# A three-block transformer layer on 8 cores: bias in one fp32r pass, eight pairs of expert outputs weighed by ScalarE and added by GpSimd, more idle matmuls at the start, and a new order

## The chip, the cores and the metric

The kernel runs on all 8 cores of one Trainium2 chip. Each core takes one of the 8 sequences (1024 tokens of 128 features) and a copy of all weights; the cores don't talk to each other. The metric is device time in microseconds (us) of the slowest core. A core has five engines that run their own instruction streams in order and meet through semaphores: TensorE (PE, with its weight loads PEld), VectorE (DVE), ScalarE (ACT), GpSimd (POOL) and SyncE (SP), which here only issues DMAs.

## The reference, cut to what matters

```python
def ffn(x, gate_w, gate_b, w1, b1, w2, b2):     # 8 experts, 128 -> 128 -> 128, top 2
    scores = x @ gate_w + gate_b
    topk_s, topk_i = top_k(scores, 2)
    comb = zeros_like(scores).at[rows, topk_i].add(topk_s)
    h = maximum(einsum('nd,edh->neh', x, w1) + b1, 0.0)
    eo = einsum('neh,ehd->ned', h, w2) + b2
    return einsum('ne,ned->nd', comb, eo)

def attn(x, ...):                               # a recurrence over the tokens
    x_sh = x shifted by one token
    key, value, rec = mixes of x and x_sh;  rec = sigmoid(rec)
    k, v, r = key @ Wk.T, value @ Wv.T, rec @ Wr.T
    a = e1 * a + e2 * v;  b = e1 * b + e2       # along the tokens, e1 and e2 from k
    return (a / b * r) @ Wo.T + bo

x = x + 0.5 * ffn(layernorm(x))
x = x + attn(layernorm(x))
x = x + 0.5 * ffn(layernorm(x))
```

All experts are computed for every token, and the weight of an expert that isn't among the best two is zero.

## The kernel before, in words

A core's 1024 tokens are four units of 256 tokens (two tiles of 128). The steps carry a unit number, `stat0.2` is the statistics of the first layernorm for unit 2; the expert steps carry a pair number j from 0 to 31: `f, u, p = split(j)` is the block (0 or 1), the unit and the pair of experts. So pairs 0 to 3 are unit 0 of the first expert block, 16 to 19 unit 0 of the second.

What runs when is set by one list written out in the file, `ORDER`. Each engine walks it and takes the steps that are its own, so the list gives the order on every engine, and an engine that waits holds up all its later steps.

A unit goes through: `stat`, `mom` (DVE), `rstd` (POOL: variance plus epsilon, power of -0.5, then the shift -mean*rstd, one instruction per tile), `norm` (ACT, scale and bias from per-token columns), `yT` (PE transpose into PSUM), `hi` (ACT copy, rounded to fp32r), `lo` (DVE, the rest). `score` gives the gate, `sc`, `best`, `comb` (DVE) the two weights per token. An expert pair is `up` (six fp32r matmuls of 256 columns: hi*hi, hi*lo, lo*hi for two experts, into one of three Z banks), `relu` (ACT, two instructions of 128x256), `down` (four fp32 matmuls of 128 columns, each two PE instructions, into one of two O banks) and `sum` (DVE, four instructions: output times weight plus running sum). The first `sum` of a unit starts from `xb`, the residual plus the weighted second bias. That comes over `cT` (two PE transposes of the 8 weights per token), `cC` (ACT copy), `bias` (two fp32 matmuls with 8 rows, four PE instructions, into the bank SM) and `xb` (DVE).

The attention block of a unit follows when its four sums are there: `x1b` (POOL), `statL` to `y2`, `diff` (POOL), `mix` (DVE), `kv` (PE), `dec` (ACT), the two scans and the reciprocals (DVE), `wkv` (POOL), `r`, `wkvr`, `o`, and `x2` (DVE), from which the second expert block starts. The scans of a unit start from the last column of the unit before.

At the start PE runs nine fp32 matmuls of an identity matrix (18 instructions) whose result nobody reads, and five more behind the first transpose. Results leave tile by tile (`store`, SP), the last ones behind the last `sum`. Parts of the file that these settings switch off (`early`, `straight`, `cbW`) issue nothing.

Of the kernel before, what the change touches and what calls it, by code (L numbers as in the profile page):

```python
# [13 lines left out]
UNIT = 256  # L14
# [15 lines left out]

STRAIGHT = ((0, 0, 0, 0), (0, 0, 0, 0))
# [3 lines left out]
stat0.0 mom0.0 rstd0.0 gatew.0 vectors.0 norm0.0 yT0.0 stat0.1 hi0.0 mom0.1 w1hi.0 lo0.0 rstd0.1 w1hi.1 w1lo.0  # L38
score0.0 w1lo.1 up.0 sc0.0 norm0.1 best0.0 up.1 stat0.2 w1hi.3 comb0.0 yT0.1 relu.0 w1lo.3 cT0.0 stat0.3 up.3 hi0.1
mom0.2 relu.1 mom0.3 rstd0.2 down.0 lo0.1 cC0.0 w1hi.2 down.1 rstd0.3 relu.3 w1lo.2 bias0.0 norm0.2 up.6 xb0.0  # L40
norm0.3 sum.0 up.2 relu.6 score0.1 wrh.0 sum.1 down.3 relu.2 sc0.1 yT0.2 best0.1 down.2 comb0.1 hi0.2 lo0.2 up.4
sum.2 up.5 relu.4 sum.3 rsum.0 relu.5 cT0.1 yT0.3 rsumC.0 x1b.0 statL.0 down.4 cC0.1 momL.0 hi0.3 rstdL.0 bias0.1
lo0.3 down.5 xb0.1 sum.4 normL.0 up.7 score0.2 sum.5 relu.7 y2T.0 down.6 sc0.2 y2.0 best0.2 diffP.0 comb0.2 score0.3
sum.6 up.8 mix_v.0 down.7 relu.8 mix_k.0 sc0.3 kv.0 mix_r.0 sum.7 tanh.0 down.8 dec.0 best0.3 x1b.1 statL.1 up.11
comb0.3 momL.1 cT0.2 up.9 rstdL.1 relu.11 ev.0 scanB.0 up.12 cC0.2 scanA.0 relu.9 r.0 rcp1.0 bias0.2 normL.1 up.13
rcp0.0 relu.12 up.10 xb0.2 relu.13 wkvP.0 y2T.1 sum.8 down.9 y2.1 relu.10 wkvr.0 diffP.1 up.15 sum.9 cT0.3 o.0
relu.15 mix_k.1 down.10 mix_v.1 cC0.3 x2.0 mix_r.1 down.11 stat1.0 tanh.1 sum.10 kv.1 mom1.0 bias0.3 sum.11 rstd1.0
dec.1 down.12 xb0.3 statL.2 x1b.2 down.13 sum.12 norm1.0 up.14 scanB.1 down.15 momL.2 relu.14 sum.13 rstdL.2 yT1.0
rcp1.1 down.14 hi1.0 normL.2 ev.1 lo1.0 r.1 scanA.1 up.19 rcp0.1 score1.0 relu.19 y2T.2 sum.14 wkvP.1 up.18 y2.2
sc1.0 up.17 diffP.2 relu.18 wkvr.1 best1.0 up.16 mix_k.2 relu.17 mix_v.2 o.1 sum.15 relu.16 kv.2 x2.1 x1b.3 down.16  # L50
comb1.0 dec.2 statL.3 cT1.0 mix_r.2 down.17 stat1.1 cC1.0 momL.3 mom1.1 tanh.2 rstdL.3 bias1.0 scanB.2 xb1.0 ev.2
rstd1.1 normL.3 sum.16 r.2 y2T.3 scanA.2 down.18 norm1.1 sum.17 y2.3 diffP.3 yT1.1 rcp1.2 down.19 hi1.1 lo1.1 rcp0.2
score1.1 up.21 sum.18 wkvP.2 up.20 relu.21 mix_v.3 up.22 wkvr.2 relu.20 mix_k.3 o.2 sum.19 relu.22 kv.3 x2.2 store.0
sc1.1 down.20 dec.3 stat1.2 best1.1 down.21 mom1.2 comb1.1 rstd1.2 mix_r.3 cT1.1 scanB.3 up.23 tanh.3 cC1.1 ev.3
# [15 lines left out]
def macaron_kernel(nc, x, packed, w1, w2, b2, att_w, out):  # L70
# [6 lines left out]
    order = parse(ORDER)  # L77

# [19 lines left out]
    def halves_inverted(u):  # L98
# [859 lines left out]
```

## Time and profile before

| | |
|---|---|
| median of the runs | 99.47 us (99.29, 99.47, 100.06) |
| profiled execution, its time | 99.3 us |
| its span on the slowest core (core 6) | 97.5 us |
| spans of the eight cores | 95.4 to 97.5 us |
| mean granted TensorE clock, slowest core | 0.964 |
| busy on the slowest core: PE, PEld, DVE, ACT, POOL | 85.9, 77.9, 77.3, 52.4, 27.7 us |

The span runs from the first to the last instruction of one core. The time of the execution is 1.8 us longer than the longest span. PE's busy time counts matmuls up to their modelled ends; how close matmuls follow each other is read from their starts or from the chain of work.

### The profile page before, as it was taken

The page shows a single profiled execution, that of the slowest core. Times are in us where ns is not written, and L with a number is a line of the kernel's source. Part 1 is how long each engine was busy: PE and PEld are TensorE (multiplying, and loading weights), DVE is VectorE, ACT ScalarE, POOL GpSimd, SP SyncE. Part 2 cuts the span into 40 slices and gives each one's busy share as a digit, 9 for nine tenths or more (in the row PEclk, how much of TensorE's full clock was granted, in tenths as well). Part 3 has the DMA queues.
Part 4 walks back from the last instruction along what each step waited for, and adds up shares of the span by engine and source line. Part 5 has one row for each costly group of instructions (what it writes and reads, how often), then busy time and mean ns, then how long its engine had stood idle before and what let it go on. Part 6 is the DMA issues. An engine that isn't in the chain of part 4 may idle for free. (4 is left out here: it accounts for less than half of the span.)

```text
span 97.5 us, 2044 instructions; the slowest of 8 cores (95.4 to 97.5 us)
## 1 busy us (share of the span) xinstructions
PE 85.9 (88%) x622; PEld 77.9 (80%) x622; DVE 77.3 (79%) x309; ACT 52.4 (54%) x134; POOL 27.7 (28%) x74
## 2 busy tenths in 40 slices
PE   3936899997998999999899968899979999999950
PEld 3935789996997989979799846899849997997840
DVE  0405664987799997999999999699989595797981
ACT  6034596844435999466559835248666445361300
POOL 5142457004320544025523285230603050000000
PEclk9999999999999999999999997599995799999999
DMA  1489300000000000000000000001000001000001
GB/s 49 116 137 370 116 0 0 0 10 0 0 0 0 3 7 0 0 0 3 3 7 0 0 0 0 0 0 55 5 0 0 3 0 54 0 7 27 27 0 54
DMA packets 3130, 2.57 MB, mean 26 GB/s; under 512 B 296, under 2 KB 2736, under 8 KB 3120
## 3 DMA queue, kind: packets, MB, share of 16 engines
q1 hardware_dynamic: 2704, 2.23, 7.7%
q10 hardware_dynamic: 416, 0.21, 1.2%
q8 instruction: 5, 0.08, 0.3%
q14 instruction: 5, 0.04, 0.1%
HBM read 1.92 MB, written 0.52 MB: 25 GB/s over the span
## 5 line engine op out<-in xcount | busy, mean ns | idle before, releaser
L891 PE MATMUL O<-w_f,H 128*128 128x128 f32 x256 | 35.4, 286 | 1.2 <-DVE X L696 1.0
L522 ACT ACTIVATE H<-Z,pack 128x256 f32<-128x256 f32 x64 | 26.0, 470 | 18.9 <-PE Z L850 18.8
L891 PEld LDWEIGHTS O<-w_f,H 128*128 128x128 f32 x256 | 32.1, 198 | 3.4 <-issue 2.6
L846 PE MATMUL Z<-y_hi,w_hi 128*128 128x256 f32 x64 | 20.4, 319 | 0.8 <-ACT y_hi L507 0.6
L850 PE MATMUL Z<-y_lo,w_hi 128*128 128x256 f32 x64 | 18.7, 292 | 0.0
L847 PE MATMUL Z<-y_hi,w_lo 128*128 128x256 f32 x64 | 18.5, 290 | 0.0
L696 DVE SCALAR_TENSOR_TENSOR OUT<-O,comb,OUT 128x128 f32<-128x128 f32 x56 | 16.5, 342 | 0.8
L696 DVE SCALAR_TENSOR_TENSOR X<-O,comb,X 128x128 f32<-128x128 f32 x56 | 15.7, 340 | 0.7 <-PE O L891 0.5
L846 PEld LDWEIGHTS Z<-y_hi,w_hi 128*128 128x128 f32 x64 | 12.6, 197 | 1.7 <-ACT y_hi L507 0.8
L850 PEld LDWEIGHTS Z<-y_lo,w_hi 128*128 128x128 f32 x64 | 12.6, 197 | 0.2 <-DVE y_lo L617 0.2
L847 PEld LDWEIGHTS Z<-y_hi,w_lo 128*128 128x128 f32 x64 | 12.7, 198 | 0.0
L500 ACT ACTIVATE Y<-X,shift,rstd 128x128 f32<-128x128 f32 x16 | 7.0, 485 | 9.2 <-POOL shift L448 9.2
L590 DVE BATCH_NORM_STATS2 st<-X 128x6 f32<-128x128 f32 x16 | 3.9, 283 | 6.1 <-DMA X<-x 6.0
L442 POOL TENSOR_SCALAR var_eps<-mv 128x2 f32<-128x2 f32 x8 | 1.8, 228 | 20.2 <-DVE mv L599 20.1
L744 DVE RECIPROCAL rcp<-B_ 128x128 f32<-128x128 f32 x8 | 7.4, 930 | 0.0
L444 POOL TENSOR_TENSOR rstd<-var_eps,minus_half 128x2 f32<-128x2 f32 x8 | 5.9, 742 | 0.7
L659 DVE TENSOR_TENSOR XB<-SM,X 128x256 f32<-128x256 f32 x8 | 3.3, 407 | 3.6 <-PE SM L871 3.6
L463 POOL TENSOR_TENSOR X1B<-X,pack 128x256 f32<-128x256 f32 x4 | 2.6, 640 | 12.3 <-DVE X L696 12.3
L500 ACT ACTIVATE Y_L<-X,shift_L,rstd_L 128x128 f32<-128x128 f32 x8 | 3.5, 485 | 4.6 <-POOL shift_L L448 4.6
L871 PE MATMUL SM<-b_f,combT 8*128 8x128 f32 x32 | 5.6, 295 | 0.0
L476 POOL TENSOR_TENSOR wkv<-A_,rcp 128x256 f32<-128x256 f32 x4 | 3.0, 739 | 8.8 <-DVE rcp L744 8.8
L799 PE MATMUL TR<-ident,Y 128*128 128x128 f32 x16 | 3.6, 307 | 2.1 <-ACT Y L500 1.8
(83 smaller groups left out, 129.2 us busy)
## 6 DMA issues: line engine op xcount, KB each, us to landing
w_f<-w SPq DMA_DIRECT2D x1, 512.0 KB, 7.7
out<-OUT SPq DMA_DIRECT2D x8, 64.0 KB, 1.5
X<-x SPq DMA_DIRECT2D x3, 128.0 KB, 6.2
w_f<-w SPq DMA_DIRECT2D x2, 128.0 KB, 4.7
w_f<-w SPq DMA_DIRECT2D x1, 256.0 KB, 6.6
att_T<-att_w SPq DMA_DIRECT2D x1, 256.0 KB, 6.4
X<-x ACTq DMA_DIRECT2D x1, 128.0 KB, 6.7
pack<-packed ACTq DMA_DIRECT2D x1, 78.5 KB, 2.8
```

The costliest lines, as they stand in the source:

```text
L444: nc.gpsimd.tensor_tensor(rstd[k][:, here(u)], var_eps[k][:, here(u)], minus_half[:], ALU.pow).then_inc(rstd_made[k], 1)
L500: last = nc.scalar.activation(Y[k][:, n], LN[k][:, n], ACT.Identity, bias=shift[k][:, n:n + 1], scale=rstd[k][:, n:n + 1])
L522: last = nc.scalar.activation(h_slot(j)[:, toks(k)], z_bank(j)[:, toks(k)], ACT.Relu, bias=b1_col[:, e:e + 1])
L590: last = nc.vector.bn_stats(st[k][:, n], LN[k][:, n])
L696: nc.vector.scalar_tensor_tensor(out=dst[:, t], in0=o_bank("down", j)[:, k * UNIT + c * P:k * UNIT + (c + 1) * P], scalar=comb[f][:, t, e: ...
L744: nc.vector.reciprocal(rcp[:, n], B_[:, n]).then_inc(rcp_made, 1)
L799: last = nc.tensor.transpose(TR[:, c * P:(c + 1) * P], Y[k][:, n], ident[:])
L846: nc.tensor.matmul(z, w1_hi[:, e], y_hi[f][:, toks(u)], start=True, stop=False)
L847: nc.tensor.matmul(z, w1_lo[:, e], y_hi[f][:, toks(u)], start=False, stop=False)
L850: last = nc.tensor.matmul(z, w1_hi[:, e], y_lo[f][:, toks(u)], start=False, stop=True)
L871: last = nc.tensor.matmul(SM[:, c * P:(c + 1) * P], combT[f][:, u, c * P:(c + 1) * P], b2_f[:], start=True, stop=True)
L891: last = nc.tensor.matmul(o_bank("down", j)[:, at:at + P], h_slot(j)[:, at:at + P], w2_f[:, PAIR * p + k], start=True, stop=True)
```

## The change

1. **Bias.** The weights per token of both tiles are split into two fp32r parts and laid side by side as three blocks (high, low, high) of 16 columns in `comb_split` (128x128, zeros elsewhere). One transpose, one ACT copy of 128x128 and one fp32r matmul of 256 columns with a block matrix `b2_split` (high, high, low) take the place of two transposes, a copy of 8x256 and two fp32 matmuls. POOL makes the split (`cs`, two instructions, ahead of `cT`). The block matrix comes over a DMA of 48 KB on ACT's queue instead of 4 KB on SP's, and is split once by ACT (`b2hi`) and DVE (`b2lo`).
2. **Weighing.** For the pairs 5, 8, 9, 12, 13, 16, 20 and 24 (eight `wa` steps stand in the order and in `SCALED`) there is no `sum`. ACT copies the four outputs with the weight as scale (`wa`), POOL adds the two experts (`fold`) and adds that to the residual (`join`), and `xb` of that unit starts from there.
3. **Layernorm.** `norm` of four of the twelve units (`norm0.0`, `norm0.3`, `norm1.3`, `normL.0`) goes from ACT to DVE, one instruction per tile, and needs no shift there. For the other eight, DVE negates the mean (`neg`, a small instruction), and POOL makes the shift of both tiles in one instruction in place of two.
4. **Start.** The idle matmuls are now 9, 2, 1, 5 and 2, each group behind a further step of unit 0 (identity, x landed, statistics, moments, rstd), all ahead of the first transpose, and 3 behind it: 22 in place of 14, 44 PE instructions in place of 28.
5. **End.** The last pair's second tile is written to the bank AT, and its first two sums may start when the first tile is done.
6. `diff.0` and `wkv.0` go from POOL to DVE, `r` waits on `ev` alone, and the order is new throughout. Code of the settings that were off is removed.

```diff
-WARM_UP = 9
-KEEP_WARM = 5
+BUSY = {'ident': 9, 'x': 2, 'stats': 1, 'moments': 5, 'rstd': 2, 'turn': 3}
+SCALED = (((), (1,), (0, 1), (0, 1)), ((0,), (0,), (0,), ()))
-NORM_ON_ACT = [('0', 0), ('0', 1), ('0', 2), ('0', 3), ('1', 0), ('1', 1), ('1', 2), ('1', 3), ('L', 0), ('L', 1), ('L', 2), ('L', 3)]
+NORM_ON_ACT = [('0', 1), ('0', 2), ('1', 0), ('1', 1), ('1', 2), ('L', 1), ('L', 2), ('L', 3)]
 ORDER = """
...
+zero.1 zero.0 stat0.0 mom0.0 rstd0.0 vectors.0 gatew.0 norm0.0 w1hi.0 yT0.0 w1lo.0 hi0.0 lo0.0 up.0 w1hi.1 score0.0
...
+stat1.0 join.12 down.14 momL.2 mom1.0 negL.2 neg1.0 cC0.3 mix_r.1 rstd1.0 wa.13 bias0.3 scanB.1 ev.1 tanh.1 down.15
+rcp1.1 fold.13 norm1.0 join.13 rcp0.1 yT1.0 r.1 hi1.0 rstdL.2 xb0.3 lo1.0 up.19 scanA.1 normL.2 sum.14 up.16 wkvP.1
...
+sc1.0 relu.17 best1.0 stat1.1 down.16 dec.2 comb1.0 mom1.1 cs1.0 statL.3 down.17 neg1.1 mix_r.2 rstd1.1 momL.3 wa.16
+cT1.0 scanB.2 ev.2 norm1.1 rcp0.2 fold.16 down.18 cC1.0 join.16 negL.3 tanh.2 yT1.1 rcp1.2 bias1.0 r.2 hi1.1 rstdL.3
...
+cT1.1 up.23 dec.3 mom1.2 fold.20 sum.19 down.21 join.20 neg1.2 store.0 cC1.1 scanB.3 rstd1.2 tanh.3 bias1.1 down.22
...
+x2.3 store.1 down.25 cC1.2 stat1.3 relu.27 join.24 mom1.3 bias1.2 down.26 rstd1.3 xb1.2 sum.25 norm1.3 sum.26 yT1.3
...
         def o_emptied(j):
+            if scaled(j):
+                return scaled_made, nth("wa", j)
+            return sum_step[split(j)[0]], sums(j) + PAIR * TILES
...
         # POOL, rsqrt
-                        for t in tiles(u):
-                            last = nc.gpsimd.tensor_scalar(shift[k][:, t:t + 1], mv[k][:, t, 0:1], rstd[k][:, t:t + 1], -1.0, ALU.mult, ALU.mult)
+                        nc.gpsimd.tensor_tensor(shift[k][:, here(u)], neg_mean[k][:, here(u)], rstd[k][:, here(u)], ALU.mult)...
+            def split_weights(f):
+                    pool.wait_ge(comb_made[f], nth(f"comb{f}", u))
+                    nc.gpsimd.tensor_copy(parts[:, 0:SPLITS:2], comb[f][:, here(u), 0:E].unsqueeze(1).to_broadcast([P, 2, TILES, E]))...
+                    nc.gpsimd.tensor_tensor(parts[:, 1], comb[f][:, here(u), 0:E], parts[:, 0].bitcast(F32), ALU.subtract)...
+            def fold_pair(j):
+                pool.wait_ge(scaled_made, nth("wa", j))
+                nc.gpsimd.tensor_tensor(fold[:, n % S_RING], S[:, n % S_RING, 0:UNIT], S[:, n % S_RING, UNIT:2 * UNIT], ALU.add)...
+            def join_pair(j):
+                nc.gpsimd.tensor_tensor(flat(XA[f][:, here(u)]), flat(onto[:, here(u)]), fold[:, s_slot(j)], ALU.add)...
...
         # ACT
+            act.wait_ge(b2_zeroed, 1)
+            act.dma_start(b2_f[0:SPLITS * TILES * E], b2).then_inc(b2_in, 16)
+            def scale_outputs(j):
+                act.wait_ge(comb_made[f], nth(f"comb{f}", u))
+                act.wait_ge(down_done, nth("down", j))
+                for k in range(PAIR):
+                    for c in range(TILES):
+                        last = nc.scalar.activation(S[:, n % S_RING, at:at + P], o_bank(j)[:, at:at + P], ACT.Copy,
+                                                    scale=comb[f][:, u * TILES + c, e:e + 1])
+                last.then_inc(scaled_made, 1)
...
         # DVE, add_bias
+                    if joined(f, u):
+                        onto = XA[f]
+                        dve.wait_ge(join_made, nth("join", joined(f, u)[-1]))
...
         # PE
+            pe.wait_ge(ident_made, 1)
+            keep_busy(BUSY["ident"])
+            pe.wait_ge(x_in[0], 16)
+            keep_busy(BUSY["x"])
+            pe.wait_ge(stats["0"], 1)
+            keep_busy(BUSY["stats"])
+            pe.wait_ge(moments["0"], 1)
+            keep_busy(BUSY["moments"])
+            pe.wait_ge(rstd_made["0"], 1)
+            keep_busy(BUSY["rstd"])
...
-                    for c, n in enumerate(tiles(u)):
-                        last = nc.tensor.transpose(SM[0:E, c * P:(c + 1) * P], comb[f][:, n, 0:E], ident[:])
+                    nc.tensor.transpose(SM[:, 0:P], comb_split[f][:, u].bitcast(F32), ident[:]).then_inc(sm_full, 1)
...
-                    for c in range(TILES):
-                        last = nc.tensor.matmul(SM[:, c * P:(c + 1) * P], combT[f][:, u, c * P:(c + 1) * P], b2_f[:], start=True, stop=True)
+                    nc.tensor.matmul(SM[:, 0:UNIT], combT[f][:, u], b2_split[:].rearrange("k c d -> k (c d)"),
+                                     start=True, stop=True).then_inc(sm_full, 1)
```

## Rows read from the trace of the kernel before

**Rows 1.** The page's part 1: busy time of each engine on core 6.

```profile
PE 85.9 (88%) x622; PEld 77.9 (80%) x622; DVE 77.3 (79%) x309; ACT 52.4 (54%) x134; POOL 27.7 (28%) x74
```

**Rows 2.** The chain that ended last, core 6: start, duration in us, engine, tile, line.

```profile
56.51 1.02 POOL rstd_L L444
...
72.35 0.38 PE Z L846
...
80.84 0.22 PE SM L823 x2
...
82.60 0.64 PE SM L871 x4
...
83.55 0.12 PE Z L847
```

**Rows 3.** Span and mean granted TensorE clock, core by core.

```profile
core 3: 97.5 us, clock 0.981
core 4: 95.5 us, clock 0.994
core 5: 95.7 us, clock 0.960
core 6: 97.5 us, clock 0.964
core 7: 95.4 us, clock 1.000
```

**Rows 4.** Stretches of core 3: PE, PEld, DVE, ACT, POOL busy, clock, DMA.

```profile
10.00:20.00 10.00, 9.79 (x67) 8.97 (x68) 6.16 (x30) 7.45 (x20) 4.32 (x11) 0.83 0.02 7
```

**Rows 5.** Stretches of core 5, the same columns.

```profile
70.00:80.00 10.00, 9.46 (x63) 8.83 (x64) 7.89 (x33) 5.37 (x14) 2.16 (x5) 0.83 0.02 7
```

**Rows 6.** Timeline of VectorE, core 6: start, us, line, operation, count.

```profile
33.40 0.68 DVE L736 TENSOR_TENSOR_SCAN B_<-e 128x256 f32<-128x256 f32 x1
...
53.06 1.12 DVE L696 SCALAR_TENSOR_TENSOR X<-O,comb,X 128x128 f32<-128x128 f32 x4
```

**Rows 7.** Groups by line, core 6: busy us, mean ns, idle before and its releaser.

```profile
L522 ACT ACTIVATE H<-Z,pack 128x256 f32<-128x256 f32 x64 | 26.0, 470 | 18.9 <-PE Z L850 18.8
...
L500 ACT ACTIVATE Y<-X,shift,rstd 128x128 f32<-128x128 f32 x16 | 7.0, 485 | 9.2 <-POOL shift L448 9.2
...
L448 POOL TENSOR_SCALAR shift<-mv,rstd 128x1 f32<-128x1 f32 x16 | 4.3, 288 | 0.8
...
L463 POOL TENSOR_TENSOR X1B<-X,pack 128x256 f32<-128x256 f32 x4 | 2.6, 640 | 12.3 <-DVE X L696 12.3
...
L749 DVE TENSOR_SCALAR r_half_w<-att_T 128x128 f32<-128x128 f32 x1 | 0.2, 214 | 0.0
```

**Rows 8.** Timeline of core 7 at the start, PE.

```profile
1.61 4.21 PE L792 MATMUL O<-ident 128*128 128x128 f32 x18 [1.61 <-POOL ident L431]
6.86 0.69 PE L799 MATMUL TR<-ident,Y 128*128 128x128 f32 x2 [1.04 <-ACT Y L500]
7.34 2.34 PE L803 MATMUL O<-ident 128*128 128x128 f32 x10
...
10.11 0.37 PE L846 MATMUL Z<-y_hi,w_hi 128*128 128x256 f32 x1
```

**Rows 9.** Timeline of core 4 at the start, PE.

```profile
7.22 1.28 PE L803 MATMUL O<-ident 128*128 128x128 f32 x10
...
8.78 0.36 PE L846 MATMUL Z<-y_hi,w_hi 128*128 128x256 f32 x1
```

**Rows 10.** Timeline of core 7 at the end, VectorE and PE.

```profile
88.89 4.55 DVE L696 SCALAR_TENSOR_TENSOR OUT<-O,comb,OUT 128x128 f32<-128x128 f32 x14
...
89.64 2.36 PE L891 MATMUL O<-w_f,H 128*128 128x128 f32 x16
```

**Rows 11.** Timeline of GpSimd, core 6.

```profile
24.05 0.71 POOL L444 TENSOR_TENSOR rstd_L<-var_eps_L,minus_half 128x2 f32<-128x2 f32 x1
...
33.57 1.01 POOL L444 TENSOR_TENSOR rstd_L<-var_eps_L,minus_half 128x2 f32<-128x2 f32 x1
```

More of the change, by code:

```diff
@@ L18 @@
 MAX8 = 8
+SPLITS = 3
 PAIR = 2
@@ L40 @@
[L40 to L54, printed above, removed]
@@ new lines @@
+hi0.1 rsumC.0 neg0.2 cC0.0 lo0.1 relu.2 rstd0.2 norm0.3 bias0.0 up.6 xb0.0 sum.0 score0.1 relu.6 up.5 norm0.2 sc0.1
+down.2 sum.1 relu.5 up.7 best0.1 sum.2 down.3 relu.7 comb0.1 up.4 sum.3 cs0.1 yT0.2 relu.4 down.5 x1b.0 statL.0
+hi0.2 cT0.1 momL.0 down.4 lo0.2 cC0.1 rstdL.0 wa.5 up.10 normL.0 score0.2 relu.10 fold.5 up.8 sc0.2 join.5 best0.2
+y2T.0 comb0.2 relu.8 bias0.1 down.6 cs0.2 xb0.1 y2.0 sum.4 up.9 up.11 relu.9 sum.6 down.8 relu.11 diff.0 down.7
+mix_k.0 wa.8 mix_v.0 yT0.3 mix_r.0 kv.0 hi0.3 sum.7 fold.8 down.9 join.8 dec.0 statL.1 x1b.1 cT0.2 down.10 momL.1
@@ new lines @@
+negL.1 lo0.3 rstdL.1 wa.9 scanB.0 up.13 ev.0 tanh.0 rcp1.0 down.11 fold.9 cC0.2 relu.13 rcp0.0 join.9 bias0.2 up.14
+normL.1 xb0.2 r.0 relu.14 scanA.0 up.12 sum.10 score0.3 relu.12 y2T.1 up.15 sc0.3 y2.1 wkv.0 down.12 diffP.1 best0.3
+wkvr.0 relu.15 comb0.3 mix_k.1 o.0 cs0.3 wa.12 mix_v.1 sum.11 kv.1 fold.12 cT0.3 x2.0 down.13 dec.1 x1b.2 statL.2
+stat1.0 join.12 down.14 momL.2 mom1.0 negL.2 neg1.0 cC0.3 mix_r.1 rstd1.0 wa.13 bias0.3 scanB.1 ev.1 tanh.1 down.15
+rcp1.1 fold.13 norm1.0 join.13 rcp0.1 yT1.0 r.1 hi1.0 rstdL.2 xb0.3 lo1.0 up.19 scanA.1 normL.2 sum.14 up.16 wkvP.1
@@ L60 @@
+store.2 cC1.3 relu.30 bias1.3 down.29 xb1.3 sum.28 up.31 relu.31 sum.29 down.30 sum.30 down.31 sum.31 store.3
 """
@@ L77, in macaron_kernel, with scaled, summed, joined @@
     order = parse(ORDER)
+    LAST = 2 * UNITS * PAIRS - 1
     def split(j):
         return j // (UNITS * PAIRS), j // PAIRS % UNITS, j % PAIRS
-    def early(f, u):
-        return STYLE[f][u] == "early"
-    def straight(j):
+    def scaled(j):
         f, u, p = split(j)
-        return early(f, u) and p < STRAIGHT[f][u]
+        return p in SCALED[f][u]
+    def summed(f, u):
+        return [j for j in range((f * UNITS + u) * PAIRS, (f * UNITS + u + 1) * PAIRS) if not scaled(j)]
+    def joined(f, u):
+        return [i for s, i in order if s == "join" and i // PAIRS == f * UNITS + u]
     def nth(name, i):
@@ L445, in step @@
                     if (k, u) in NORM_ON_ACT:
+                        mine = [n for s, n in order if s == f"rstd{k}" and (k, n) in NORM_ON_ACT]
+                        pool.wait_ge(neg_made[k], nth(f"neg{k}", u))
                         pool.wait_ge(rstd_made[k], n)
-                        for t in tiles(u):
-                            last = nc.gpsimd.tensor_scalar(shift[k][:, t:t + 1], mv[k][:, t, 0:1], rstd[k][:, t:t + 1], -1.0, ALU.mult, ALU.mult)
-                        last.then_inc(shift_made[k], 1)
@@ L801, in step @@
                     if name == "yT0" and u == 0:
-                        for _ in range(KEEP_WARM):
-                            nc.tensor.matmul(O[0][:, 0:P], ident[:], ident[:], start=True, stop=True)
+                        keep_busy(BUSY["turn"])
                 return step
@@ L940 @@
     att_w = np.stack([np.asarray(w).T for w in (L0_attn_Wk, L0_attn_Wv, L0_attn_Wr, L0_attn_Wo)], axis=1)
+    E, b2 = L0_ffn_b2.shape[0], np.asarray(L0_ffn_b2)[::-1]
+    b2_rows = np.zeros((SPLITS, TILES, E, TILES, P), b2.dtype)
+    for c in range(TILES):
+        b2_rows[:, c, :, c] = b2
     repeated = {
```

329 lines of the change are left out of this document (142 added, 187 removed).

## The prediction, made before the changed kernel ran

> **What bounds the kernel now.** I read the busy times first, then the chain that ended last, then the cores against each other. In the busy times [rows 1] two engines stand close together near the top: PE with 85.9 us and DVE with 77.3 of a span of 97.5, while ACT has 52.4 and POOL 27.7. So work that goes from the first two to the last two can shorten the run, if the order keeps its shape.
>
> The chain [rows 2] shows two stretches. From about 48 to 72 us it runs over DVE, broken by the layernorm's detour over POOL (the 1.02 us row at 56.51 is one such piece). From 72.35 to the last sums it is PE, matmul behind matmul. Here one also reads what a PE instruction costs on the path, free of the modelled ends: 0.12 us for an fp32r pass of 256 columns, 0.64 for the four instructions of a bias, 0.22 for the two transposes of `cT`.
>
> The cores run the same program, so they are experiments already made [rows 3]. Core 3 had the half clock for a third of the stretch from 10 to 20 us (granted 0.83 [rows 4]): 0.17 x 10 = 1.7 us of PE's time lost, and it ended 2.1 us behind core 7, which lost none. Early on, then, PE's time counts in full. Core 5 lost the same 1.7 us between 70 and 80 [rows 5] and more before, and ended only 0.3 behind core 7. So in the middle PE has slack, and something else sets the pace, which by the chain is DVE and the detour over POOL.
>
> **The change part by part.** The sum is made against the profiled execution, 99.3 us, which is 97.5 of span and 1.8 around it; the median of the runs, 99.47, is 0.2 above it.
>
> *Bias.* Per unit four PE instructions at 0.64 become one fp32r pass of 256 columns. The trace has it with other operands, 0.12. Two transposes at 0.22 become one at 0.11. That is 0.52 + 0.11 = 0.63 per unit, and 8 x 0.63 = 5.1 us less on PE. Ahead of it stand two small instructions more on POOL (`cs`), by the shift's row 0.29 each [rows 7], 0.58 together. The way from `comb` to `xb` is thus as long as before (0.58 more, 0.63 less), and what that engine has queued ahead of `cs` comes on top.
>
> *Weighing.* Each of the eight pairs takes four DVE instructions away, 1.12 us in a row [rows 6], together 9.0. DVE gets eight instructions of `norm` (the 128x128 tensor-scalar at 0.214 [rows 7], 1.7), eight `neg` and `b2lo` (at most 0.214 each, 1.9), and `diff.0` and `wkv.0` (not on DVE in this trace; between nothing and POOL's 0.64, I take the latter, 1.3). Net 9.0 - 4.9 = 4.1 us less. Where it falls matters. Up to 40 us the pairs 5, 8 and 9 leave (3.4) and nearly all additions come (4 of the 4.9), so nothing is gained there. Between 40 and 75 us the pairs 12, 13, 16 and 20 leave (4.5), against five `neg` (1.0): 3.5 us less in the stretch where DVE is on the chain.
>
> ACT gets 32 copies of 128x128 with a per-token scale. No row shows one. A relu with a per-token bias on twice the width takes 26.0 / 64 = 0.41 in a row [rows 7], a norm on the same width but with two columns 0.44 (7.0 / 16). The bounds are nothing and 0.44; I take 0.41, so 1.6 per pair and 13.0 in all, against 3.5 for eight norms that leave: 62 us of busy time. While ACT makes these 1.6 us, `relu`, `hi` and `norm` behind them wait; the cover is that ACT sat 18.9 us waiting for `up` before its relus [rows 7]. If it is gone, a pair costs up to 1.6.
>
> POOL gets 16 additions of 128x256, 0.64 each by the one that it makes already [rows 7], 10.2 us; 16 instructions of `cs`, 4.6; it loses 16 of the 24 single shifts (4.6) and two steps at 0.64. About 37 us of 97: no bound by its sum. But `rstd` is on the chain, and in the new order six of the `rstd` steps (L.1, 1.0, L.2, L.3, 1.2, 1.3) stand behind a `fold` and a `join`, which wait for `wa`, which waits for `down`. The cost per place lies between a gain of 0.29 (one shift instruction less, nothing in the way) and 1.6 + 2 x 0.64 = 2.9. I take one addition in the way less the shift, 0.35, so 2.1 for six, as the adds fit POOL's waits for DVE; for ACT's part I add 0.3.
>
> `xb` waits for the last `join`, and the unit's two or three sums wait for `xb`, which keeps two O banks full; PE covers that with `up` steps of 0.71 us (six passes at 0.12), which need no O bank.
>
> *Start.* 38 instructions without result now stand ahead of the first transpose, not 18. At the pace of the first 18 (4.21 us, 0.23 each [rows 8]) they end at 10.3 us; with the last 20 at core 4's pace (0.13 each [rows 9]) at 8.4. The transpose began at 6.86 [rows 8], so it comes 1.5 to 3.5 us later. Behind it stand six, not ten, and the first `up` starts at about 9.5 in the good case and 12.2 in the bad one, against 8.78 on core 4 and 10.11 on core 7 [rows 8, 9]. That `norm0.0` on DVE is ready some 0.9 us earlier is thus lost. But core 4 was 1.3 us ahead here and ended 0.1 us behind core 7 [rows 3]: a start between 8.8 and 10.1 is worth nothing. I take 0, with 2.1 for the bad case. The larger bias DMA (48 KB) and its issue on ACT's queue fall before ACT's first norm: 0.
>
> *End.* The last pair's two halves in two banks let the last sums start half a `down` (0.55 us) earlier. But DVE runs 14 sums from 88.89 to 93.44 without a hole, while PE ends its last two pairs at 92.0 [rows 10]: the sums of the pair before fill that time. I take 0, at best 0.6.
>
> *Sum.* First 40 us: PE's four biases, 4 x 0.63 = 2.5, of which I count 2.0, as the first one lies where PE still waits for data. Middle: DVE's 3.5. From 72 us on: PE's last two biases, 1.3. Together 6.8 less; against it 2.4 of new waits. 99.3 - 6.8 + 2.4 = 94.9 us.
>
> **A rule that speaks against it.** The same power instruction of `rstd` took 0.71 us at 24.05 and 1.01 at 33.57 [rows 11], the second time beside a scan, which reads two operands from SBUF [rows 6]. In the Trainium skill, "GPSIMD Engine Reference", section "1. Specifications", says that GpSimd's way into SBUF is shared with VectorE and that the two contend when VectorE's instruction has two SBUF inputs; by that rule the additions moved to GpSimd get longer beside scans and mixes, as the row was. Without the rule the sum stays 94.9; with it, see the second rival.
>
> **The rivals.**
>
> *All waits hidden.* The additions fit into POOL's waiting times and the 2.4 don't come: 92.5. For it speaks POOL's low total, against it that its waits lie just where `rstd` comes. With PE's five biases counted in full and the end's 0.6, 91.
>
> *Additions stretched, or a cold start.* Each of two additions at six places gets 0.3 longer as the power did, and half of them meet the chain: 94.9 + 1.8 = 96.7. Or all 38 first instructions run at the slow pace: 94.9 + 2.1 = 97.0. For the second speaks core 7, whose ten instructions took 2.34 us [rows 8] against 1.28 on core 4; against it, that the new ones leave no pause in between.
>
> *The change doesn't pay.* PE's saved time becomes waiting, since the middle is a chain of latencies over five engines, and the join takes the place of the sums on it: 99.3. Against it stands core 3.
>
> *POOL's queue becomes the path.* One mechanism: `rstd` behind `fold` and `join` behind `wa` behind `down`, at six places. From 6.8 / 6 = 1.13 us per place it eats the whole gain. At 1.5, half of the possible 2.9, it gives 99.3 - 6.8 + 9.0 = 101.5. For it speaks that `rstd` lies on the chain already; against it that the join's pair is the first of its unit, so that its `down` is long done when `rstd` of a later step comes.
>
> **How the numbers follow.** The forecast, 94.9 (93 to 96.5), gets 0.45; all hidden 0.18; stretched or cold 0.16; no pay 0.10; POOL's queue 0.11. Faster by over 1% are the first three, 0.79; within 1%, about what a measurement of this kernel can tell from no change, 0.10; slower 0.11. The range goes from 91.0 to 99.3: it leaves out the slower case, half of the unchanged one and the tip of the best, 0.19.
>
> **What would show it.** Right: a bias of one pass near 0.12 us, and PE's busy time near 81; DVE near 73, ACT near 62, POOL near 37; no DVE wait for `join` above 0.5 us; `rstd` within 0.7 us of its moments. Wrong: `rstd` starting more than 1.1 us behind its moments at several places, four weighings that take over 1.9 us, a first `up` after 11 us, or a chain that runs over `wa` and `fold` for more than a few us. If the time is right with DVE still on the chain from 48 to 72, the stretch was mis-shared, not mis-summed.

## The result and the profile after

The changed kernel takes 93.27 us (median; before in the same runs 99.59): a ratio of 0.935, interval 0.931 to 0.939. The forecast was 94.9, its range 91.0 to 99.3. The gain is 6.3 us where 4.4 was expected. Ratios leave out executions in which the cores of one die had a lower granted clock than the others; a median may hold one.

The page of the changed kernel, part 1, core 4 (answers [rows 1], that is, the same view as there):

```profile
PE 80.2 (88%) x606; PEld 74.5 (82%) x606; DVE 74.8 (82%) x296; ACT 56.3 (62%) x159; POOL 38.6 (42%) x90
```

PE (81 was predicted) came out as summed, POOL (37) 1.6 us above. DVE fell by 2.5 us and not by 4.1, and ACT stayed far under the 62. Most of both misses is in the groups by line, core 4 (busy us, mean ns, idle before; answers [rows 7]):

```profile
L534 ACT ACTIVATE H<-Z,pack 128x256 f32<-128x256 f32 x64 | 26.4, 477 | 10.7 <-PE Z L857 10.7
L496 ACT ACTIVATE S<-O,comb 128x128 f32<-128x128 f32 x32 | 9.1, 373 | 2.0 <-DVE comb L666 1.8
L431 POOL TENSOR_TENSOR fold<-S 128x256 f32<-128x256 f32 x8 | 6.0, 752 | 5.7 <-ACT S L496 5.5
L445 POOL TENSOR_TENSOR XA<-X,fold 128x256 f32<-128x256 f32 x6 | 4.4, 728 | 0.4
L623 DVE TENSOR_SCALAR Y<-X,mv,rstd 128x128 f32<-128x128 f32 x6 | 1.8, 340 | 0.5 <-POOL rstd L410 0.5
L623 DVE TENSOR_SCALAR Y_L<-X,mv_L,rstd_L 128x128 f32<-128x128 f32 x2 | 1.0, 554 | 0.8 <-POOL rstd_L L410 0.8
```

Four weighings take 9.1 / 8 = 1.14 us, not 1.6. The eight `norm` on DVE take 2.8, not 1.7. An addition on POOL takes 0.73 to 0.75, not 0.64.

The chain that ended last, core 4 (start, duration; answers [rows 2]):

```profile
16.72 0.12 PE SM L865
...
31.01 0.84 POOL fold L431
...
31.92 0.73 POOL XA L445
...
33.61 0.73 POOL rstd_L L410
...
54.46 1.04 ACT S L496 x4
```

The bias is one piece of 0.12 instead of 0.64. In return the chain now runs over `fold` and `join` (written XA, together about 7 us) and behind them over `rstd`. The prediction had named a chain over `wa` and `fold` of more than a few us as a sign of being wrong; it came, and the time was still shorter than forecast. From 57.78 to 74.65 the chain is still about half DVE, broken by `cs`, `fold`, `join` and `rstd` on POOL.

Span and clock of two cores (answers [rows 3]), then core 3 from 10 to 20 us (answers [rows 4]) and core 5 from 70 to 80 (answers [rows 5]):

```profile
core 4: 91.3 us, clock 1.000
core 7: 90.1 us, clock 0.999
```

```profile
10.00:20.00 10.00, 9.36 (x78) 8.91 (x77) 8.50 (x45) 7.58 (x21) 4.04 (x10) 1.00 0.02 5
```

```profile
70.00:80.00 10.00, 7.99 (x65) 7.40 (x65) 8.23 (x36) 3.77 (x12) 3.56 (x7) 1.00 0.05 15
```

No core lost clock in this execution (none is below 0.999). Core 7 went from 95.4 to 90.1 us, so 5.3; the slowest core from 97.5 to 91.3, so 6.2. Core 7 is also the earliest starter of the changed kernel, so the medians say more: over all executions on record, the cores with a granted clock of 0.998 or more (below: undisturbed cores) have a median span of 95.4 us before and 90.7 after. That is 4.7 of the 6.3 us. The other 1.6 is that the cores end closer together, and so much is the most that the clock can have in the gain: in the profiled execution before, the two slowest had a granted clock of 0.981 and 0.964 [rows 3].

The start on PE, cores 7 and 4 (answers [rows 8, 9]), and the end on DVE, core 7 (answers [rows 10]):

```profile
1.61 5.95 PE L800 MATMUL O<-ident 128*128 128x128 f32 x38 [1.61 <-POOL ident L394]
7.40 0.38 PE L818 MATMUL TR<-ident,Y 128*128 128x128 f32 x2
...
8.25 0.39 PE L853 MATMUL Z<-y_hi,w_hi 128*128 128x256 f32 x1
```

```profile
1.61 7.27 PE L800 MATMUL O<-ident 128*128 128x128 f32 x38 [1.61 <-POOL ident L394]
...
9.58 0.39 PE L853 MATMUL Z<-y_hi,w_hi 128*128 128x256 f32 x1
```

```profile
83.58 3.90 DVE L702 SCALAR_TENSOR_TENSOR OUT<-O,comb,OUT 128x128 f32<-128x128 f32 x12
87.41 0.73 DVE L702 SCALAR_TENSOR_TENSOR OUT<-AT,comb,OUT 128x128 f32<-128x128 f32 x2
```

The first `up` starts at 8.25 and 9.58. At the end the sums still run without a hole from 83.06 on, now into the second bank. From the start of the last `xb` to the end of the span it is 7.6 us on core 7 in both kernels (87.81 to 95.4, 82.50 to 90.1).

### The profile page after: what moved, and what is told of

It is laid out like the page before. It is cut to its first block, busy times and chain, and to the rows that moved or that the text cites. A ratio compares the mean times of both kernels' runs of the same rounds, so it can differ in the third digit from the quotient of the medians.

```text
span 91.3 us, 2071 instructions; the slowest of 8 cores (90.1 to 91.3 us)
## 1 busy us (share of the span) xinstructions
PE 80.2 (88%) x606; PEld 74.5 (82%) x606; DVE 74.8 (82%) x296; ACT 56.3 (62%) x159; POOL 38.6 (42%) x90
## 4 chain that ended last, share of the span: by engine, by line
PE 34%; DVE 23%; POOL 18%; issue 15%; ACT 6%; DVEq 0%; POOLq 0%
PE O L879 10%; DVE OUT L702 9%; PE O L800 9%; POOL XA L445 4%; POOL fold L431 4%; PE Z L853 4%; PE Z L857 3%; PE Z L854 3%; POOL rstd_L L410 2%; DVE X L702 2%; PE TR L818 2%; POOL rstd L410 2%; DVE comb L666 2%; DVE XB L677 1%; POOL X1B L450 1%
## 5 line engine op out<-in xcount | busy, mean ns | idle before, releaser
L879 PE MATMUL O<-w_f,H 128*128 128x128 f32 x252 | 33.7, 278 | 2.7 <-ACT S L496 1.5
L879 PEld LDWEIGHTS O<-w_f,H 128*128 128x128 f32 x252 | 30.6, 191 | 4.4 <-issue 4.2
L702 DVE SCALAR_TENSOR_TENSOR OUT<-O,comb,OUT 128x128 f32<-128x128 f32 x42 | 12.6, 344 | 0.6
L702 DVE SCALAR_TENSOR_TENSOR X<-O,comb,X 128x128 f32<-128x128 f32 x36 | 10.3, 343 | 0.2
L496 ACT ACTIVATE S<-O,comb 128x128 f32<-128x128 f32 x32 | 9.1, 373 | 2.0 <-DVE comb L666 1.8
L800 PE MATMUL O<-ident 128*128 128x128 f32 x44 | 8.1, 366 | 1.6 <-POOL ident L394 1.6
L800 PEld LDWEIGHTS O<-ident 128*128 128x128 f32 x44 | 7.8, 279 | 1.6 <-POOL ident L394 1.6
L431 POOL TENSOR_TENSOR fold<-S 128x256 f32<-128x256 f32 x8 | 6.0, 752 | 5.7 <-ACT S L496 5.5
L423 POOL CAST comb_split<-comb 128x32 fp32r<-128x32 f32 x8 | 1.8, 225 | 14.7 <-DVE comb L666 14.7
L519 ACT ACTIVATE y_hi<-TR 128x256 fp32r<-128x256 f32 x8 | 3.1, 383 | 6.5 <-PE TR L818 6.5
```

What stands on the lines that cost most here:

```text
L431: nc.gpsimd.tensor_tensor(fold[:, n % S_RING], S[:, n % S_RING, 0:UNIT], S[:, n % S_RING, UNIT:2 * UNIT], ALU.add).then_inc(fold_made, 1)
L496: last = nc.scalar.activation(S[:, n % S_RING, at:at + P], o_bank(j)[:, at:at + P], ACT.Copy, scale=comb[f][:, u * TILES + c, e:e + 1])
L702: nc.vector.scalar_tensor_tensor(out=dst[:, t], in0=out_bank(j, c)[:, k * UNIT + c * P:k * UNIT + (c + 1) * P], scalar=comb[f][:, t, e:e + ...
L800: nc.tensor.matmul(O[0][:, 0:P], ident[:], ident[:], start=True, stop=True)
L879: last = nc.tensor.matmul(out_bank(j, c)[:, at:at + P], h_slot(j)[:, at:at + P], w2_f[:, PAIR * p + k], start=True, stop=True)
```

## The experiments

The theory after the result was the prediction's own: PE's bias pays early and late, DVE's relief pays between 40 and 72 us, and the waits on POOL take some of it back. Rivals: the gain is the clock's; the relief of DVE is off the path; POOL's waits cost much more or nothing.

### The parts undone

**Bias.** The new kernel with the bias of before:

```diff
-nc.tensor.matmul(SM[:, 0:UNIT], combT[f][:, u], b2_split[...], start=True, stop=True)
+for c in range(TILES):
+    nc.tensor.matmul(SM[:, c*P:(c+1)*P], combT[f][:, u, c*P:(c+1)*P], b2_f[:], start=True, stop=True)
-... cs0.0 ... cs1.3 ...      (steps taken out of ORDER, with zero, b2hi, b2lo)
```

> The changed kernel with the bias path of before (two transposes, two fp32 matmuls, no split on GpSimd), all else and the order of the other steps as in the changed one. Theory of the prediction: PE's time counts early and late, 2.0 + 1.3 us, so about 96.6; with all of the 5.1 us on the path 98.4. Rival (the new order hides it): PE has slack everywhere and the shorter way without the split even helps, 92.8 to 94.

Measured 96.85 us, ratio 0.975 (0.967 to 0.983): 3.6 us over the changed kernel. The prediction had 2.0 + 1.3. On undisturbed cores the median span is 94.2, so 3.5. Where it falls is in the table below.

**Bias alone**, in the order of before. All twelve `norm` stay on ACT and take their shift from the new one-instruction form:

```diff
 (ORDER of before)  ... mom0.0 neg0.0 rstd0.0 ... comb0.0 cs0.0 ... 
+nc.vector.tensor_scalar(neg_mean[k][:, here(u)], mv[k][:, here(u), 0], -1.0, None, ALU.mult)
```

> The kernel before with the new bias path alone (its split on GpSimd, and the one-instruction shift), in the order of before, with the old idle matmuls, all norms on ScalarE, all pairs on VectorE. Theory of the prediction: 3.3 us of PE's time on the path, so 96.3 against 99.6. Rival (without the new order nothing is gained, as the split takes what the matmuls give): 99 to 100.

Measured: ratio 0.990 (0.983 to 0.997), so 1.0 us and not 3.3 (the medians, 99.77 and 99.82, are level). The start varies much here: on the eight cores `xb0.0` comes between 14.15 and 18.76 us. From there to the end each takes 79.3 to 79.4, against 79.9 on the undisturbed cores before, so 0.5 for seven of the eight biases. By itself it says that the bias is worth little without the rest. But the groups by line of its DVE, core 7, show what else the edit had added:

```profile
L613 DVE TENSOR_SCALAR neg_mean<-mv 128x2 f32<-128x2 f32 x8 | 1.4, 169 | 0.3
L613 DVE TENSOR_SCALAR neg_mean_L<-mv_L 128x2 f32<-128x2 f32 x4 | 0.7, 171 | 0.1
L586 DVE TENSOR_TENSOR b_split<-b_f,b_split 16x256 fp32r<-16x256 f32 x1 | 0.4, 444 | 0.0
```

That is 2.5 us more on DVE. Whether these cost anything in the order of before wasn't run; the run with both parts undone, below, says what the bias is worth beside a loaded DVE.

**No weighing.** All pairs summed on DVE, in the new order with the biases and sums moved to where two O banks allow it:

```diff
-SCALED = (((), (1,), (0, 1), (0, 1)), ((0,), (0,), (0,), ()))
+SCALED = (((), (), (), ()), ((), (), (), ()))
```

> The changed kernel with all 32 pairs weighed and summed by VectorE; the bias steps of six units are moved ahead, since their O banks are only freed by sums, and the eight sums stand soon behind their matmuls. Theory of the prediction: VectorE is on the chain from 40 to 75 us, so 3.5 us come back, about 96.8, with up to 2 more as this order was not made for it. Rival (off the path): the time stays within 1 us of 93.3.

Measured 116.37 us, ratio 1.173 (1.161 to 1.184). PE waited 13.5 us before its `down` for sums on DVE (core 0), and the granted clock was 0.89 to 0.91 on all cores. It says nothing on DVE's share: the new order needs the banks that the weighing empties early. The two parts can't be taken apart this way.

### What a microsecond of DVE and of POOL costs

**DVE burden.** Beside each weighing DVE gets four operations of 128x128 into a buffer that nobody reads:

```diff
+def burden(j):
+    for n in range(PAIR * TILES):
+        nc.vector.scalar_tensor_tensor(out=scratch[:, 4 * s_uses.index(j) + n], in0=X0[:, u * TILES], scalar=1.0, in1=X0[:, u * TILES], ...)
-steps = {"wrh": halve_r, ...
+steps = {"wa": burden, "wrh": halve_r, ...
```

> The changed kernel with one more set of four 128x128 operations of DVE, into a buffer that nobody reads, at each of the eight places where ScalarE weighs. So DVE makes again as much as the weighing took from it (32 instructions of about 0.28 us, some 9 us), and nothing else changes. What it leaves out: nothing, the extra results are not used. My theory (between 40 and 72 us the freed DVE time is on the path, before that little): 98, from 96.8 to 100. Rival (DVE's relief is off the path and the gain came from the order and the bias): under 94.5. If every added microsecond counts: 102.

Measured 99.6 us, ratio 1.002 (0.993 to 1.012): the whole gain is gone. DVE's busy time on core 7 rose from 74.65 to 81.68, so 7.0 us, and the time by 6.3: 0.90 per microsecond. On undisturbed cores the median span is 96.4, so 5.7 more and 0.81 per microsecond. DVE then has 4.6 us more to do than in the kernel before (77.07): the burden prices DVE's time, it doesn't take back just what the change saved. The two runs that split the burden show where.

**Half the burden**, at pairs 12, 13, 16, 20, and in the other run at 5, 8, 9, 24:

```diff
+    if j not in (12, 13, 16, 20): return      # the other run: (5, 8, 9, 24)
```

> The extra DVE operations of the run with the burden at all eight places (6.3 us slower than the changed kernel for 7.1 us of them), now only at the four places of pairs 12, 13, 16 and 20, some 3.5 us between 40 and 70 us. The extra results are not used. My theory (the relief pays in the middle, where DVE is the bound): 96.3 to 96.8, as much as it adds. Rival (the relief pays all along, by its share): 96.3 too, so the run with the other four tells them apart. Rival (the middle is bound by something else): under 95.

> The same operations only at the places of pairs 5, 8, 9 and 24: three between 20 and 40 us and one at about 77. The extra results are not used. My theory (before 40 us PE is the bound and DVE has room, so the additions cost little there): 93.5 to 94.5. Rival (DVE's time is on the path before 40 us as well): 96 to 96.5.

Measured 97.16 (ratio 0.975, 0.971 to 0.980) and 97.53 (0.979, 0.975 to 0.983): 3.9 and 4.3 over the changed kernel. The theory fell on the second run: the side places cost as much as the middle. On undisturbed cores they cost more: the median span is 92.6 with the burden in the middle and 94.7 with the other, so 1.9 and 4.0 over the 90.7. The step `xb` on DVE, once per unit, is a good mark for this, as it has the same place in all these kernels. For the changed kernel, core 7:

```profile
25.41 0.42 DVE L677 TENSOR_TENSOR XB<-SM,XA 128x256 f32<-128x256 f32 x1
35.00 0.42 DVE L677 TENSOR_TENSOR XB<-SM,XA 128x256 f32<-128x256 f32 x1
45.19 0.36 DVE L677 TENSOR_TENSOR XB<-SM,XA 128x256 f32<-128x256 f32 x1
```

The full burden, core 7:

```profile
25.94 0.42 DVE L678 TENSOR_TENSOR XB<-SM,XA 128x256 f32<-128x256 f32 x1
38.05 0.35 DVE L678 TENSOR_TENSOR XB<-SM,XA 128x256 f32<-128x256 f32 x1
49.78 0.36 DVE L678 TENSOR_TENSOR XB<-SM,XA 128x256 f32<-128x256 f32 x1
```

From `xb0.1` to `xb0.2` 12.11 us instead of 9.59: 2.5 more for the burdens at pairs 8 and 9. From there to `xb0.3` 11.73 instead of 10.19: 1.5 more for 12 and 13. So DVE's time counts nearly in full from 25 to 45 us, and before 40 most of all. Why 2.5 for two burdens of 0.82 (four operations from start to start of the next)? DVE's timeline of that kernel, core 7, and POOL's beside it:

```profile
29.23 0.48 DVE L718 SCALAR_TENSOR_TENSOR mixed_k<-diff,pack,yT 128x256 f32<-128x256 f32 x1
29.63 0.89 DVE L778 SCALAR_TENSOR_TENSOR scratch<-X 128x128 f32<-128x128 f32 x4
30.44 0.95 DVE L718 SCALAR_TENSOR_TENSOR mixed_v<-diff,pack,yT 128x256 f32<-128x256 f32 x1
31.31 0.94 DVE L718 SCALAR_TENSOR_TENSOR mixed_r<-diff,pack,yT 128x256 f32<-128x256 f32 x1
```

```profile
30.27 0.83 POOL L432 TENSOR_TENSOR fold<-S 128x256 f32<-128x256 f32 x1 [3.60 <-ACT S L497]
31.18 0.79 POOL L446 TENSOR_TENSOR XA<-X,fold 128x256 f32<-128x256 f32 x1
```

The two mixes that the burden pushed beside `fold` and `join` take 0.95 and 0.94 instead of 0.48. Two burdens and that: 1.64 + 0.93 = 2.57, the 2.5 that were measured. The burden is thus a little more than its own instructions, and 0.90 per microsecond holds for DVE's busy time, in which the longer mixes are counted.

Of the middle run's 3.9, some is not the burden: its cores 2, 6 and 7 ended at 95.2 to 95.4 and core 1 at 92.6. From 78 to 88 us, cores 7 and 1 (PE, PEld, DVE, ACT, POOL, granted clock):

```profile
78.00:88.00 10.00, 8.50 (x60) 8.12 (x59) 6.10 (x27) 3.28 (x9) 1.57 (x5) 0.83 0.06 19
```

```profile
78.00:88.00 10.00, 8.15 (x66) 7.44 (x65) 7.80 (x33) 3.75 (x10) 0.65 (x3) 1.00 0.06 15
```

On core 1 the middle burden cost 92.6 - 90.3 = 2.3 us for its four places; the rest on the slowest core goes with the clock.

**Both undone**: the old bias and the full burden (the two edits above together; the burden is the stand-in for DVE's relief).

> The changed kernel with the old bias and with the extra DVE operations at all eight places, whose results are not used: only the new order, the new idle matmuls and the weighing's other costs are left of the change. Theory (DVE's relief and PE's shorter bias each pay only where the other engine doesn't bind, as the bias in the old order paid 1): 100.3 to 101.3. Rival (the two savings add up: 3.6 + 6.3): 103.

Measured 101.91 us, ratio 1.020 (1.010 to 1.029), between theory and rival. The burden costs 5.1 beside the old bias (96.85 to 101.91) and 6.3 beside the new one; the old bias costs by the ratios 1.7 with the burden and 3.9 without. These intervals alone allow that the two savings don't overlap. The undisturbed cores settle it: their median span is 90.7 in the changed kernel, 94.2 with the old bias, 96.4 with the burden and 97.2 with both (97.0 to 98.2). So the old bias costs 3.5 alone and 0.8 beside the burden, and the burden 5.7 alone and 3.0 beside the old bias. The shorter bias pays in full only where DVE has little enough to do, and DVE's time only where PE is relieved; that the bias alone brought so little in the order of before agrees with this.

**POOL burden.** One more addition of 128x256 behind each `fold`:

```diff
+nc.gpsimd.tensor_tensor(scratch[:, n], flat(X0[:, here(split(j)[1])]), flat(X0[:, here(split(j)[1])]), ALU.add)
```

> The changed kernel with one more addition of 128x256 on GpSimd, into a buffer that nobody reads, behind each of the eight folds, so ahead of the join and of the rstd steps queued behind it: 8 x 0.73 = 5.8 us more on POOL. My theory of the prediction (each of six places has its rstd on the path): 97.5, all of it 99. Rival (POOL has room at these places, since the order gives the rstd time): 93.2 to 94.5.

Measured 95.73 us, ratio 0.962 (0.952 to 0.971): 2.5 us for eight additions that took 4.9 us of POOL, so 0.50 per microsecond. That lies between theory and rival: POOL hides half of what it is given at these places.

**Stretch by stretch.** Within one kernel the undisturbed cores go from `xb` to `xb` in the same time to about 0.1 us (one exception stands below), and differ in their start. So one can read where each edit costs. The table has what each stretch takes longer than on core 1 of the changed kernel, in us, on one core with a granted clock of 1.000: core 1, and core 0 for both undone. The first stretch starts at the first `up`, the last ends with the span; below each stretch stand the burdened pairs.

| | to xb0.0 | xb0.1 | xb0.2 | xb0.3 | xb1.0 | xb1.1 | xb1.2 | xb1.3 | end | sum |
|---|---|---|---|---|---|---|---|---|---|---|
| pairs | | 5 | 8, 9 | 12, 13 | 16 | 20 | 24 | | | |
| old bias | 0.5 | 0.5 | 0.4 | 0.3 | 0.0 | 0.6 | 0.3 | 0.6 | 0.0 | 3.2 |
| DVE burden | 0.0 | 0.7 | 2.5 | 1.5 | 0.3 | 0.8 | 0.5 | 0.0 | 0.0 | 6.4 |
| both | 0.5 | 0.5 | 2.0 | 1.4 | 0.2 | 0.8 | 1.0 | 0.6 | 0.0 | 7.0 |
| POOL burden | 0.0 | 0.2 | 1.2 | 0.7 | 0.1 | 0.4 | 0.1 | 0.0 | 0.0 | 2.7 |

The bias costs early and late and nothing between `xb0.3` and `xb1.0` (45 to 57 us). From `xb0.1` to `xb0.3` both burdens and the old bias cost: no single engine is the bound there. Bias and burden alone add up to 9.7, both together cost 7.0, and 2.1 of the difference lies before `xb0.3`. The 0.7 for pair 5 shows on three of the eight cores, on the other five it is 0.

### Start and clock

**Old idle matmuls** in the changed kernel, then **21 in three groups** (42 PE instructions; none while PE waits for moments and `rstd`), then the **new ones in the kernel before**:

```diff
-BUSY = {'ident': 9, 'x': 2, 'stats': 1, 'moments': 5, 'rstd': 2, 'turn': 3}
+BUSY = {'ident': 9, 'x': 0, 'stats': 0, 'moments': 0, 'rstd': 0, 'turn': 5}    # old
+BUSY = {'ident': 10, 'x': 3, 'stats': 0, 'moments': 0, 'rstd': 0, 'turn': 8}   # 21 in three groups
```

> The changed kernel with the idle matmuls of before (9 ahead, 5 behind the first transpose). Theory of the prediction: the start is worth nothing either way, so 93.3 us within 0.6, though the first up starts 1 to 2 us earlier on some cores. Rival (the clock): part of the 6.3 us came from matmuls at the half clock that the kernel before had and the changed one has not, and the longer row of idle matmuls is what keeps the clock; then some cores show a granted clock of 0.96 to 0.98 and starts at the slow pace again, and the time is 94.5 to 96.

> The changed kernel with 21 instructions without result ahead of the order (ten, then three, then eight behind the first transpose) instead of 22 matmuls in six groups, and none while PE waits for the moments and rstd. Theory (the held transpose costs about a microsecond, the clock has to be kept): 92.3. Rival (what the start wins is lost to a clock that falls on some cores, as the slowest core decides): 93.2.

> The kernel before with the new groups of matmuls without result alone: the same bias, the same additions, the same order. My theory (they only keep the clock, and hold the first transpose longer): no change, 99.0 to 100.5. Rival (part of the gain is an even clock on all cores at the start): 97.5 to 98.5, with the slow first ten instructions of cores 0 and 7 gone.

Measured 93.24 (ratio 0.938, 0.930 to 0.946), 93.29 (0.938, 0.928 to 0.948), and for the kernel before 99.91 (1.000, 0.989 to 1.011). The idle matmuls move the time in neither kernel. In the changed one two effects cancel, as its cores show with the old idle matmuls:

```profile
core 0: 90.8 us, clock 0.981
...
core 5: 91.0 us, clock 1.000
core 6: 88.7 us, clock 0.993
```

Most cores end about a microsecond earlier (88.7 to 89.8), as their first `up` comes at 7.2 to 7.9 us. But core 0 lost clock, and on core 5 the ten instructions without result behind the transpose took 2.34 us instead of 1.28, so its first `up` came at 8.92. The time is that of the slowest core. Why the changed kernel keeps its clock where the kernel before loses it stays open: with the new idle matmuls the kernel before still had cores at 0.978 to 0.982.

**More weighing**, to beat the changed kernel: pairs 21 and 25 weighed too.

```diff
-SCALED = (..., ((0,), (0,), (0,), ()))
+SCALED = (..., ((0,), (0, 1), (0, 1), ()))
+ORDER: ... cC1.1 wa.21 scanB.3 rstd1.2 fold.21 tanh.3 join.21 ... rcp1.3 xb1.1 ... mom1.3 wa.25 ... rstd1.3 fold.25 norm1.3 join.25 xb1.2 ...
```

> The changed kernel with ten pairs instead of eight weighed by ScalarE: pairs 21 and 25 too, so eight sums of 0.34 us fewer on DVE, eight weighings of 0.29 us more on ACT, two folds and two joins of 0.75 us more on POOL. If DVE still binds there: 8 x 0.34 x 0.89 = 2.4 less, against 4 x 0.75 x 0.5 = 1.5 on POOL, so 92.4. Rival (the join, which the unit's last two sums now wait for, takes the place of the sums): 93.3 to 94.5.

Measured 96.76 us, ratio 0.973 (0.967 to 0.978): 3.5 slower than the changed kernel, past the rival's 94.5. On DVE and in a stretch of core 7:

```profile
67.46 0.42 DVE L677 TENSOR_TENSOR XB<-SM,XA 128x256 f32<-128x256 f32 x1 [1.19 <-POOL XA L445]
78.17 0.42 DVE L677 TENSOR_TENSOR XB<-SM,XA 128x256 f32<-128x256 f32 x1 [0.75 <-POOL XA L445]
```

```profile
78.00:88.00 10.00, 8.57 (x49) 8.38 (x48) 4.64 (x20) 3.01 (x8) 0.57 (x3) 0.66 0.05 15
```

DVE waits for the `join` (in the changed kernel it never does), `xb1.1` comes 2.5 us later (67.46 against 64.99), and in the last stretch the granted clock fell to 0.66. The second `join` of a unit took the place of the sums, with this placing of the steps; others weren't tried. No run beat the changed kernel.

## Why the prediction was right, and where not

The time lies in the range, and the sign and the likeliest case came out as forecast; the parts did so only in part. The sum was made against the slowest core, but nothing in it is about the clock that some cores lose: on undisturbed cores the gain is 4.7, near the 4.4 of the sum, and the 1.6 by which the time came out shorter is as much as the cores end closer together. That 4.4 and 4.7 lie so near is partly luck. A rough account on undisturbed cores, in us: the bias 3.5 (undone), DVE 2.4 less busy time on core 7 (77.07 to 74.65) at 0.81, an estimate of 2.0. Together 5.5, so the new waits, the order, the start and the overlap of the two savings cost 0.8 together. The prediction had 3.3 + 3.5 - 2.4: it took 1.5 too much for DVE and 1.6 too much for what goes against it.

- **Bias, 3.3: right** in mechanism and size, and nearly in place (0.12 on the chain; undone, 1.7 us up to `xb0.3` against the forecast 2.0, and 1.5 behind `xb1.0` against 1.3). What the sum didn't have is that its worth hangs on DVE's load: with the burden on DVE the same step is worth 0.8, and in the order of before it brought 0.5 to 1.0. (8 x 0.63 is 5.0 and not 5.1; the sum doesn't use it.) The reading of core 5 behind it left out the start. Core 5 was ahead of core 7 in the kernel before:

```profile
14.30 0.42 DVE L659 TENSOR_TENSOR XB<-SM,X 128x256 f32<-128x256 f32 x1 [1.50 <-PE SM L871]
```

```profile
15.49 0.42 DVE L659 TENSOR_TENSOR XB<-SM,X 128x256 f32<-128x256 f32 x1 [1.34 <-PE SM L871]
```

  From this `xb0.0` on core 5 took 81.4 us and core 7 79.9, so its lost clock cost 1.5 us and not 0.3: PE has less slack in the middle than was read.
- **DVE, 3.5 in the middle alone: over-sized and misplaced.** The four burdens in the middle, 4 x 0.82 = 3.3 us, cost 1.9 by the medians of undisturbed cores (2.3 on core 1), those of the side places 4.0. The sum had DVE's time in the middle only. In the stretch up to 40 us it struck a balance of DVE's work (3.4 leave, 4 come) and wrote "nothing is gained there"; no run tests the balance, but the burden at pairs 8 and 9 cost 2.5 us between 25 and 35 us, so work that comes or goes there isn't free. PE is busy 9.94 of 10 us there (core 7, 20 to 30) and DVE 8.41, and yet DVE's time counts in full: PE's share in a window doesn't make it the only bound. Core 3's clock (its `xb0.0` is already 2.1 us behind core 7's) in the kernel before shows that PE's time counts early, not that DVE's doesn't. Whether DVE's counted there before the change wasn't run. And the saving was smaller than summed, since `norm` took 0.34 and 0.55 instead of 0.21.
- **New waits, 2.4: over-sized with its sign seen.** With order, start and overlap they come to 0.8; alone no run has them. The prediction took as a sign of being wrong that `rstd` starts over 1.1 us behind its moments at several places. That happened, on core 4 first DVE, then POOL:

```profile
42.69 0.23 DVE L607 BATCH_NORM_AGGREGATE mv_L<-st_L 128x2 f32<-128x6 f32 x2
```

```profile
43.70 0.79 POOL L410 TENSOR_TENSOR rstd<-var_eps,minus_half 128x2 f32<-128x2 f32 x1
...
44.78 0.72 POOL L431 TENSOR_TENSOR fold<-S 128x256 f32<-128x256 f32 x1
45.58 0.72 POOL L445 TENSOR_TENSOR XA<-XA,fold 128x256 f32<-128x256 f32 x1
46.28 0.22 POOL L408 TENSOR_SCALAR var_eps_L<-mv_L 128x2 f32<-128x2 f32 x1
```

  The moments of `rstdL.2` are there at 42.92, and POOL comes to it at 46.28, 3.4 us later, behind `rstd1.0`, `fold.13` and `join.13`. At L.3 it is 2.7 us, at 1.2 it is 1.25. Meanwhile DVE goes on without a pause (at 43.44 a mix, at 43.84 a scan), so the late start costs less than its length. The time lies nearer to the rival with all waits hidden (92.5) than to the forecast, but hidden they are not: the chain on core 4 runs through these very steps, and POOL's own burden costs 0.50 per microsecond, nearly in full at pairs 8 and 9 (1.2 of two additions of 0.61), over half at 12 and 13 (0.7), and next to nothing at 16 and 24. What the order alone gives isn't known, as no run has it without the relief of DVE.
- **ACT, 13.0: over-sized**; 9.1, and 2.0 us of idle time before it. On the chain the weighing stands once, with 1.04 at 54.46.
- **Start, 0: right in the time of the slowest core, wrong in its reason.** "A start between 8.8 and 10.1 is worth nothing" held in the kernel before, where core 4 waits for `comb` and core 7 comes to the same step without a wait:

```profile
11.75 0.38 PE L823 MATMUL SM<-ident,comb 128*8 128x128 f32 x2 [1.05 <-DVE comb L652]
```

```profile
11.84 0.38 PE L823 MATMUL SM<-ident,comb 128*8 128x128 f32 x2
```

  In the changed kernel the start counts in full: a first `up` at 8.25 ends at 90.1, one at 9.58 at 91.3, and span less first `up` is 81.7 to 81.9 on all eight cores. The new idle matmuls cost the undisturbed cores 1.3 us (median 89.4 with the old ones, 90.7 with the new), and the cores that lose clock or start slowly with the old ones give it back in the time. **End, 0**: right; the last stretch is 7.6 us in both kernels.
- **DVE waiting for `join`: none**, as predicted. The rival of POOL's queue as the path fell with the time; the run with two more weighed pairs shows how near it was.

## What to carry to other kernels

Price a microsecond of each engine by adding idle work at the places where the change takes work away: here DVE counts 0.90 and POOL 0.50, and one look at `xb` unit by unit says where. Undo two parts together as well as one by one: here the old bias and the burden on DVE cost 3.5 and 5.7 us alone and 6.5 together. Compare cores with the same clock first, then ask what the slowest core adds. That one engine's time counts in a stretch, as a core with a lower clock shows, doesn't mean that another's doesn't. Before a part is called worthless alone, look at what else its edit put on other engines, and whether it pays only beside another part.

## What was not expected of the hardware

VectorE and GpSimd lengthen each other, and by more than the one power instruction of [rows 11] let one think (0.30). In the changed kernel, core 4, DVE and POOL:

```profile
50.44 0.84 DVE L717 SCALAR_TENSOR_TENSOR mixed_v<-diff,pack,yT 128x256 f32<-128x256 f32 x1 [0.18 <-POOL diff L457]
51.21 0.47 DVE L717 SCALAR_TENSOR_TENSOR mixed_k<-diff,pack,yT 128x256 f32<-128x256 f32 x1
```

```profile
50.37 0.64 POOL L450 TENSOR_TENSOR X1B<-X,pack 128x256 f32<-128x256 f32 x1
```

The mix beside an addition takes 0.84, the next one 0.47. In the burdened kernel it was 0.95 and 0.94. Where the mix started first, it was the addition that grew: on core 7 a mix from 29.49 took 0.48, and `fold` from 29.72 took 0.82 instead of 0.72. The sums, which read one operand from PSUM, took 1.12 for four there (from 29.88) beside this `fold`, as much as those of [rows 6] without any work on POOL. The Trainium skill, "SBUF — State Buffer", section "Who interferes with whom", says that a VectorE instruction with two SBUF inputs contends with a GpSimd instruction that reads SBUF, and that one with at most one SBUF input, outside VectorE's two-port modes, doesn't. These rows agree with both halves.
